# Decoder layer on one core: the stacks of self attention are loaded one pair later, from a loop that cross attention shares

**Trace summary.** How to read it: one execution, slowest core, us unless ns; L and a number is a source line. 1 busy time by engine, 2 the same in 40 slices (tenths; PEclk the granted TensorE clock), 3 DMA queues, 4 the chain that set the end, 5 groups by cost and what they waited for, 6 DMA issues and landing times.

```text
span 885.2 us, 12635 instructions
## 1 busy us (share of the span) xinstructions
PE 745.5 (84%) x3665; PEld 383.3 (43%) x3691; DVE 486.9 (55%) x1000; ACT 298.4 (34%) x462; POOL 182.7 (21%) x213
## 2 busy tenths in 40 slices
PE   5977789989889999593507979799999999989996
PEld 2633233333233333151304238465556666655553
DVE  2758688888688883563506666531133433432556
ACT  1531245555455656531002842111112222211221
POOL 4421011121121121421400310274000000007600
PEclk9998599999999999888555988899999999999998
DMA  9466445425235212339790249952012222213401
GB/s 260 143 143 166 106 84 121 90 56 121 63 70 120 60 60 61 91 109 113 132 104 6 108 151 324 349 188 81 1 53 87 85 88 86 86 60 95 119 24 48
DMA packets 89040, 95.46 MB, mean 108 GB/s; under 512 B 34740, under 2 KB 76545, under 8 KB 86660
## 3 DMA queue, kind: packets, MB, share of 16 engines
q1 hardware_dynamic: 81149, 82.72, 37.3%
q0 software_dynamic: 3072, 8.39, 3.0%
q10 hardware_dynamic: 4776, 3.82, 1.8%
HBM read 57.70 MB, written 36.81 MB: 107 GB/s over the span
## 4 chain that ended last, share of the span: by engine, by line
PE 67%; DVE 13%; DMA 10%; issue 5%; ACT 2%; POOL 1%; SPq 1%; DVEq 0%; another core or an unknown queue 0%; PEld 0%; ACTq 0%; POOLq 0%; PEldq 0%
PE PS L1151 12%; PE PS L1193 9%; PE PS L958 9%; PE PS L893 7%; DVE tops L1332 6%; PE PS L945 6%; PE PS L1161 6%; PE PS L1212 5%; DMA region_r<-xq_parts_d 3%; DMA xq_parts_d<-region_m 3%; PE PS L912 3%; PE PS L1046 2%; DVE region_s L1398 1%; PE PS L898 1%; PE PS L1183 1%
## 5 line engine op out<-in xcount | busy, mean ns | idle before, releaser
L781 ACT ACTIVATE region_r<-PS 128x1024 f32<-128x1024 f32 (+3 forms) x224 | 176.8, 839 | 127.8 <-PE PS L945 126.5
L1332 DVE TENSOR_REDUCE tops<-PS 128x1 f32<-128x512 f32 (+3 forms) x304 | 186.6, 655 | 46.3 <-PE PS L898 24.2
L893 PE MATMUL PS<-region_r 96*128 96x512 bf16 (+3 forms) x384 | 117.3, 351 | 28.7 <-DVE tops L1332 20.8
L1151 PE MATMUL PS<-feat_b,region_s 128*128 128x512 f32 (+1 forms) x256 | 116.9, 602 | 1.0 <-DVE region_m L1658 1.0
L958 PE MATMUL PS<-region_r 128*32 128x512 f32 (+3 forms) x896 | 98.5, 513 | 0.5 <-ACT region_r L781 0.4
L893 PEld LDWEIGHTS PS<-region_r 96*128 96x128 bf16 x384 | 34.3, 99 | 134.4 <-DVE tops L1332 118.1
L945 PE MATMUL PS<-region_r 128*128 128x512 bf16 (+3 forms) x362 | 85.6, 330 | 6.7 <-DMA region_r<-region_r 4.5
L1193 PE MATMUL PS<-region_r,region_m 128*128 x188 | 88.7, 594 | 0.4 <-ACT region_m L843 0.4
L653 POOL TENSOR_SCALAR_AFFINE_SELECT region_r<-region_r 128x512 f32<-128x512 f32 x64 | 40.6, 635 | 200.1 <-ACT region_r L781 200.1
L1606 DVE TENSOR_TENSOR region_w<-region_m,PS 128x512 f32<-128x512 f32 x32 | 21.9, 687 | 98.3 <-PE PS L1151 98.3
L1151 PEld LDWEIGHTS PS<-feat_b,region_s 128*128 128x128 f32 x256 | 49.3, 193 | 51.4 <-issue 50.0
(11 more groups left out here) (141 smaller groups left out, 846.8 us busy)
## 6 DMA issues: line engine op xcount, KB each, us to landing
region_r<-in_rw_dram SPq DMA_DIRECT2D x12, 1024.0 KB, 12.5
slots_x_d<-ntop SPq DMA_DIRECT2D x8, 768.0 KB, 5.3
region_r<-xq_parts_d SPq DMA_DIRECT2D x12, 512.0 KB, 17.1
region_m<-slots_x_d SPq DMA_DIRECT2D x47, 128.0 KB, 2.0
slots_y_d<-region_m SPq DMA_DIRECT2D x47, 128.0 KB, 1.7
o_self_d<-region_s SPq DMA_DIRECT2D x16, 256.0 KB, 2.0
o_cross_d<-region_s SPq DMA_DIRECT2D x16, 256.0 KB, 2.0
q_parts_d<-region_m SPq DMA_DIRECT2D x8, 384.0 KB, 2.5
```

The lines of the kernel that those rows point to most:

```text
L781: act.activation(probs[0:A.keys, st % A.slots, 2 * hp:2 * hp + 2, q0:CH], PS[0:A.keys, 2 + 2 * hp:4 + 2 * hp, q0:CH], ACT.Exp, scale=SCALE ...
L893: mm = pe.matmul(bank[:, a * w:(a + 1) * w], q_st[0:A.max_rows, p, h0 + a, i * P:(i + 1) * P], k_st[0:A.max_rows, p, h0 + a, kc * CH:kc * ...
L1151: mm = pe.matmul(PS[:, 2 * (h % 2) + w, :], ws[:, k, h * P:(h + 1) * P], feat_b[:, k, bass.ds(n * CH, CH)], start=(k == 0), stop=(k == KD ...
L1332: v.tensor_reduce(tops[:, h0:h0 + nh, i, kc], PS[:, bank0 + k % 2, 0:nh * w].rearrange("p (a w) -> p a w", a=nh), AX.X, ALU.max).then_inc( ...
```

**Starting point.**

- median of 3 runs: 886.92 us (885.53 to 891.76)
- profiled execution: 886.92 us
- its span: 885.2 us
- TensorE busy: 745.5 us (84%)
- VectorE busy: 486.9 us (55%)
- ScalarE busy: 298.4 us (34%)
- GpSimd busy: 182.7 us (21%)

**Reference program.**

```python
q = q * gate[None, :, :, None]
scores = jnp.einsum('bhqd,bhkd->bhqk', q, k) / scale
scores = jnp.where(jnp.asarray(causal), scores, -jnp.inf)
attn = jax.nn.softmax(scores, axis=-1)
out = jnp.einsum('bhqk,bhkd->bhqd', attn, v)
...
x = _layernorm(x + _L0_attn_ref(x, ...), axis=-1)
x = _layernorm(x + _L0_xattn_ref(x, ctx_1024, ctx_1024, mask_BxS2_bf1, ...), axis=-1)
x = _layernorm(x + _L0_ffn_ref(x, ...), axis=-1)
```

**Patch.** Both attentions get one SyncE routine. In self attention the pairs 0 to 5 become a hardware loop with the pair as a register, and the stacks of pair n + 2 are loaded at the head of pair n, once the values of pair n - 1 are done (before: the stacks of pair n + 3 after the scores of pair n, ahead of its second store). Cross attention keeps its order.

```diff
-            def self_attention(A, s, dst_d, in_sems):
+            def attention(A, s, dst_d, in_sems):
+                def pair(n, p, last):
+                    store_output(A, s, dst_d, n, 0)
+                    if A.causal and not last:
+                        store_top_rows(A, s, n + 1, (p + 1) % RING)
+                    if A.causal:
+                        zero_slots(n)
+                    store_output(A, s, dst_d, n, 1)
+
                 for c in range(CPB):
                     sync.sem_inc(s.o_stored[c], 16)
-                store_top_rows(A, s, 0, 0)
-                stack_context()
-                load_stacks(s, 2, 2)
-                for n in range(NN):
-                    if n == NN - 2:
-                        for c in range(CPB):
-                            sync.wait_ge(s.o_stored[c], 16 * (NG + 1))
-                            load_output(in_sems, dst_d, c)
-                    store_output(A, s, dst_d, n, 0)
-                    if n < NN - 1:
-                        store_top_rows(A, s, n + 1, (n + 1) % RING)
-                    zero_slots(n)
-                    if n + RING < NN:
-
-                        sync.wait_ge(s.scores_ready, 2 * A.ns * (n + 1))
-                        load_stacks(s, n + RING, n % RING)
-                    store_output(A, s, dst_d, n, 1)
+                if A.causal:
+                    store_top_rows(A, s, 0, 0)
+                    stack_context()
+                if A.causal:
+                    with sync.Fori(0, LOOPS) as i:
+                        for p in range(RING):
+                            n = RING * i + p
+
+                            sync.wait_ge(s.values_done, A.slots + A.ns * n)
+                            load_stacks(s, n + 2, (p + 2) % RING)
+                            pair(n, p, False)
+                else:
+                    for n in range(NG + 1):
+                        pair(n, n % RING, False)
+
                 for c in range(CPB):
                     sync.wait_ge(s.o_stored[c], 16 * (NG + 1))
                     load_output(in_sems, dst_d, c)
+                if not A.causal:
+                    for n in range(NG + 1, NN - 2):
+                        pair(n, n % RING, False)
+                pair(NN - 2, (NN - 2) % RING, False)
+                pair(NN - 1, (NN - 1) % RING, True)
```

More of the change, by code:

```diff
@@ L511, in cross_attention @@
                     load_output(in_sems, dst_d, c)
-                for n in range(NG + 1, NN):
-                    pair(n)
+                if not A.causal:
[3 more added lines that the diff above has]
+                pair(NN - 1, (NN - 1) % RING, True)
                 for c in range(CPB):
@@ L528, in _ @@
             sync.wait_ge(v_ready, 2 * NCH)
-            self_attention(SELF, ss, o_self_d, oT_in)
+            attention(SELF, ss, o_self_d, oT_in)
             sync.wait_ge(pads_zero, 3)
@@ L555, in _ @@
             sync.wait_ge(n1.out_ready, NT)
-            cross_attention(CROSS, cs, o_cross_d, oxT_in)
+            attention(CROSS, cs, o_cross_d, oxT_in)
             sync.wait_ge(cs.values_done, CROSS.slots + CROSS.ns * NN)
```

**Forecast.** Self attention was taken as bound by TensorE, busy 30.5 to 31.0 of 34 us, so new waits reach the end. Five late stacks, 5 x 2 = 10 us over 887, gave a forecast of 896.5 us, range 886.5 to 909.

**Effect.** New time over old: 1.0118, so slower.

| | before | after |
|---|---|---|
| median | 887.23 us (885.53 to 891.76, 4 runs) | 898.34 us (896.58 to 900.55, 4 runs) |
| ratio | | 1.0118, 95% interval 1.0075 to 1.0163 |
| profiled span | 885.2 us | 899.1 us |

A forecast was written before the change was run, and what follows sets the result against it.

The forecast's parts named there:

- Slack of 13 us before, none after: Self attention's stack loads: before, landing near 182.7 and asked for near 196.2; after, 165.7 against 163.2.
- The loads come 2 us too late, five times, 10 us in all: Self attention: loads behind the previous pair's second store land about 2 us after TensorE asks; 5 x 2 = 10 us.
- 1 us for the store's own 256 KB: SyncE's queue: the 256 KB store just ahead of the loads, 2.0 us alone, adds about 1 us to their landing.
- the register work of the loop: SyncE's hardware loop in self attention: some register work per load, a few tenths of a us.
- A wait goes to the end almost whole: Self attention: TensorE is busy 30.5 to 31.0 of 34 us, so its new waits reach the end almost whole.
- The strongest way to the other side: Self attention: without 768 KB of zeros ahead, loads land before 163.2, time stays at 887; chance of within 1% 0.44.
- Rows of maxima and cross attention off the path: Query rows land in 1.9 us, asked for three steps later; cross attention keeps its order of stores; neither costs time.

**Why the prediction was right.**

The main cause of the 11.1 us is the order in which SyncE issues its transfers in self attention. It first issues the second output store of the previous pair and then the six loads of the stack that TensorE asks for in the same pair. The last load lands 12.5 us after that store, TensorE asks after 10.2 us, and this happens for five of the eight pairs: five waits, 11.3 us in all, none of which were there before. With the loads ahead of the store and the loop kept, the kernel takes 888.4 us beside 888.9 us of the kernel before; with the order of the change and no loop it takes 897.3 us beside the same 888.9. The Trainium skill, "DMA: Bandwidth & Descriptors", section "Anatomy of one DMA — SWDGE (gpsimd) path", says that a wait for a semaphore happens on the issuing sequencer and not in the DMA engines; the trace agrees, since the loads start 0.68 us after the store that waited, though their own wait, for the values of the pair before, would have been over some 7 us sooner: with the loads put ahead of that store they start 7.5 us before it.

Point by point:

- *Slack of 13 us before, none after.* Right. When they started 7.5 us ahead of the second store instead of 14.6 us, the loads still cost nothing (888.4 us).
- *The loads come 2 us too late, five times, 10 us in all.* Right: 2.0 to 2.4 us, 11.3 us in all. The terms inside it were less exact. The last load was to be issued 3.5 us behind the store and to land 8.1 us later, with 1 us for the store's own 256 KB. It was issued 4.2 us behind and took 8.3 us. The 1 us for the store is thus nearly absent, and an issue that is 0.7 us slower filled its place. Part of this is the register work of the loop, which the forecast left out of the sum as a few tenths of a us: with the loop unrolled the last load is issued 3.5 us behind the store, and the waits are 1.7 us each in the mean.
- *A wait goes to the end almost whole.* Right for the waits: about 0.3 us of each is made good, because a short wait for VectorE behind it is gone. With the loads put behind the first store of the pair, another 10 us later, six waits of 12.75 us made 76.5 of the 83.0 us that self attention grew. What was not foreseen are two side effects of nearly the same size. TensorE's granted clock fell to 0.50 for some us after three of the five waits and cost 4.4 us. And VectorE's pause of 2.6 us where its loop branches back, which with the fall of the clock behind it cost 3.6 us before the change, now lies inside a wait, all but 0.5 us of it. That these cancel, and that the forecast of 10 us in all comes so near the measured 11.1, is in part luck; the forecast had neither. In the kernel with the loads moved ahead of the store the pause shows again, as it should.
- *The strongest way to the other side: the loads land in time, because no store of 768 KB of zeros is ahead of them any more.* It did not come: the last load took 8.3 us instead of 8.1.
- *Rows of maxima and cross attention off the path.* Right: no new wait of TensorE for these rows, and behind self attention both kernels need 515 us.

The Trainium skill, "TensorE: Matmul & The Clock Gate", section "HAM oscillation — how this bites in real kernels", describes a wait for DMA after which the next group of matmuls starts on the lower clock; the traces agree for all six waits of about 12.7 us and for three of the five of 2.0 to 2.4 us, not for the other two, and show that a wait can cost more than its own length.

**What to carry to other kernels.**

When an engine issues all transfers in its own order, a transfer moved behind another one inherits the wait of that one, even if its own condition is met long before. Work out two times from the last transfer ahead of it: when the data land, with the issue of every transfer in the group, and when the first reader asks; a large slack may shrink to nothing in one reordering, and cutting the late group in half may already be enough. Count the register work of a hardware loop as part of the issue where the slack is near zero: here 0.3 us before the first load and as much again over the other five went with waits that are 0.6 us longer in the mean than with the loop unrolled. It is no fixed price: where SyncE's loop branched back, the loads started 1.1 us behind the store, and the wait was the shortest of the five.

**What the runs showed of the hardware that was not expected.**

- A wait of TensorE of 2.0 to 2.4 us was followed by a stretch at 1.2 GHz in three of five cases, at a cost of 1.2 to 1.6 us each; waits of about 12.7 us were followed by it in six of six. The length does not decide it: it came after 2.12, 2.37 and 2.44 us and not after 2.02 and 2.40. With the loop unrolled it came after one of five waits, that of 1.75 us and not the longest of 1.95. After VectorE's pause at the branch, where TensorE waited 2.0 to 2.2 us, it came in the kernel before and in the one with all loads early, but not in the one with only the query loads late.
- VectorE stood still for 2.65 us where its hardware loop branches back, and TensorE 2.1 us behind it. The Trainium skill, "Runtime: NRT & Kernel Launch", section "Instruction fetch mechanics", says that a taken branch to a page of instructions that is not loaded stalls the engine until it is fetched. The trace shows a pause with no releaser at this place and of this size, and in the queues of the transfers from 231 to 234 us a packet for instructions, as there is none from 198 to 201 us at the same place of the pair before:

```profile
q14 instruction: 1, 0.01, 0.6%
```

  That agrees with such a fetch; which engine the packet is for is not shown, and that the pause is this fetch was not tried.
